# Expert layers: the shared expert's part and the routed blocks as one program part, with the first two blocks transposed inside the shared part

## The diff under test

The two parts of an expert layer become one: `routed_blocks` no longer opens a block of its own but returns one function for each engine, which the shared expert's part calls at its end, so that each engine goes on without a barrier. The PSUM banks and the semaphores of the shared part are used on (`unit(b)` is `b + 8`, counting the shared expert's 8 tiles as units before the blocks), and waits for the shared part's last products stand where memory is used anew. PE transposes the gathered rows of block 0 ahead of the shared expert's last down product, and those of block 1 after it. `end_tables`, which makes `raw_at`, moves forward by one tile on DVE. The clearing of `acc_rows[1]` has a semaphore of its own, and the eighth row buffer is the cleared tile.

```diff
             @block.sync
             def _(sp):
...
                     sp.wait_ge(x_done, t + 1)
                     sp.dma_start(acc_rows[0][t * P:(t + 1) * P, :], m.x[:, t, :]).then_inc(rows_out, 16)
                 sp.dma_start(acc_rows[0][S:S + P, :], m.x[:, 0, :]).then_inc(rows_out, 16)
+                routed.sync(sp)
...
             @block.gpsimd
...
                         ap=token_of[:, n:n + 1].bitcast(U32), axis=0)).then_inc(gathered[0][n], 16)
+                routed.gpsimd(pool)
...
             @block.tensor
...
                     if t == COUNT_AT:
                         count()
                     if t >= 2:
+                        if t == T + 1:
+                            routed.turn_rows(pe, -2, -2)
                         down(t - 2, t % 2)
                 pe.wait_ge(table_done, 3)
                 opening["pe"] = load_at(pe, 0)
+                routed.turn_rows(pe, -1, -1)
+                routed.tensor(pe)
...
             @block.vector
...
                     if t == T - 1:
                         place_experts()
-                    if t == T:
                         end_tables()
                     if t >= 2:
                         add(t - 2, t % 2)
...
-        block = ctx.enter_context(nc.Block())
...
+    def unit(b):
+
+        return b + T
...
+    def turn_rows(pe, b, c):
+        r = (c + 2) % RING
+        pe.wait_ge(gathered[r], gather_count(b, c))
+        if some(b + 1):
+            pe.wait_ge(tx_lo, b + 1)
+        for k in range(KT):
+            last = nc.tensor.transpose(tx[c % 2][:, k * P:(k + 1) * P], rows[r][:, k * P:(k + 1) * P], m.ident[:, :])
+        last.then_inc(tx_done, 1)
...
+        def open_blocks():
+            expert, at = opening["act"]
+            act.wait_ge(raw_ready, expert)
+            act.sem_inc(act_go, 1)
+            for k in range(SPLIT):
+                nc.scalar.copy(w_hi[0][:, k, :], raw_slice(at, k)).then_inc(hi_gu, 1)
+                if k == 0:
+                    turned_hi(-2, -2)
+            turned_hi(-1, -1)
+            act.wait_ge(y_done, T)
+            nc.scalar.copy(down_hi[0][:, :, :], raw_down(at)).then_inc(hi_down, 1)
...
+            if there(n) and n >= FIRST_ROWS:
+                if n == RING - 1:
+                    pool.wait_ge(acc_cleared, 16)
+                if n == IN_XN and m.tables is not None:
+                    pool.wait_ge(y_done, T)
```

More of the change, by code:

```diff
@@ L269, in load_raw @@
             eng.dma_start(raw[:, at + GU_COLS:at + W_COLS], m.dram["w_down"][e]).then_inc(raw_in[slot], 16)
-        with ExitStack() as part:
+        with ExitStack() as banks:
+            part = ExitStack()
             def sb(what, shape, dt=F32):
@@ L275, in pb @@
             def pb(what, shape, dt=F32):
-                return part.enter_context(nc.psum_tensor(f"{name}_{what}", shape, dt))
+                return banks.enter_context(nc.psum_tensor(f"{name}_{what}", shape, dt))
             w_hi, w_lo = (sb(f"w_{what}", [P, W_COLS], F32R) if early is None else early[:, :, :].rearrange("p k w -> p (k w)")
@@ L322, in moe_layer @@
             raw_f = sb("raw_f", [1, NB])
+            part.close()
             turn = [pb(f"turn{s}", [P, CH]) for s in range(2)]
@@ L354, in load_at @@
                 return eng.value_load(raw_at[0:1, b:b + 1], min_val=0, max_val=(RAW - 1) * W_COLS)
-            block = part.enter_context(nc.Block())
+            routed = routed_blocks(m, name, sem, banks, xn_rows, acc_rows, raw, raw_in, load_raw, down_w,
+                                   silu, z, zt_hi, zt_lo, token_of, expert_of, raw_at, first_of, gathered, rows_out, acc_cleared, zeros,
+                                   (gu, y, logits, turn), (gu_done, silu_done, z_done, zt_done, zt_hi_done, zt_lo_done, y_done, x_done),
+                                   opening)
+            block = banks.enter_context(nc.Block())
             @block.sync
@@ L528, in _ @@
                 opening["act"] = act.value_load(expert_of[0:1, 0:1], min_val=1, max_val=E), load_at(act, 0)
+                routed.scalar(act)
             @block.vector
@@ new lines, in _, with __init__, routed_blocks, sb @@
+                routed.vector(dve)
+class Routed:
+    def __init__(self, sync, gpsimd, turn_rows, tensor, scalar, vector):
+        self.sync, self.gpsimd, self.turn_rows, self.tensor, self.scalar, self.vector = sync, gpsimd, turn_rows, tensor, scalar, vector
+def routed_blocks(m, name, sem, ctx, xn_rows, acc_rows, raw, raw_in, load_raw, down_w,
+                  silu, z, zt_hi, zt_lo, token_of, expert_of, raw_at, first_of, gathered, rows_out, acc_cleared, zeros,
+                  banks, unit_sems, opening):
+    nc = m.nc
+    gu, y, tx, tz = banks
+    gu_done, silu_done, z_done, tz_done, tz_hi, tz_lo, y_done, x_done = unit_sems
+    def sb(what, shape, dt=F32):
+        return ctx.enter_context(nc.sbuf_tensor(f"{name}_{what}", shape, dt))
+    if m.tables is not None:
+        perm_row_i, perm_col_i = sb("perm_row_i", [P, H], I32), sb("perm_col_i", [P, KT], I32)
+        perm_row, perm_col = sb("perm_row", [P, H]), sb("perm_col", [P, KT])
+        index_row, index_col = sb("perm_index_row", [P, H]), sb("perm_index_col", [P, KT])
+    out_rows = [m.xn[:, s, :] for s in range(OUTS)]
+    xn_half = m.xn[:, OUTS:T, :].rearrange("p t h -> p (t h)")
+    rows = [xn_half[:, s * ROW:(s + 1) * ROW] for s in range(IN_XN)] + m.in_spare
+    rows += [sb(f"rows{s}", [P, ROW])[:, :] for s in range(len(rows), RING - 1)] + [zeros[:, :]]
+    xt_plain = [xn_half[:, IN_XN * ROW + s * PLAIN * P:IN_XN * ROW + (s + 1) * PLAIN * P].rearrange("p (k c) -> p k c", k=PLAIN)
+                for s in range(2)]
+    w_hi = [sb(f"w_hi_{s}", [P, SPLIT, 2 * FI], F32R) for s in range(2)]
+    w_lo = [sb(f"w_lo_{s}", [P, SPLIT, 2 * FI], F32R) for s in range(2)]
+    def down_buffers(half, early, at):
+        spare = [half[:, k:k + IT, H:2 * H] for k in range(0, KT, IT)]
+        if early is None:
+            return spare + [m.tables.both[:, k:k + IT, :] for k in range(at, at + KT, IT)]
+        flat = early[:, :, :].rearrange("p k w -> p (k w)")
+        return spare[:1] + [flat[:, s * IT * H:(s + 1) * IT * H].rearrange("p (i h) -> p i h", i=IT) for s in range(3)]
+    down_hi = down_buffers(m.xt_hi, m.qkv_hi, 0)
+    down_lo = down_buffers(m.xt_lo, m.qkv_lo, KT)
+    raw_ready, act_go = sem("raw_ready"), sem("act_go")
+    hi_gu, hi_down, lo_gu, lo_down = sem("hi_gu"), sem("hi_down"), sem("lo_gu"), sem("lo_down")
+    gathered, gathered_start = gathered
+    scattered, scattered_start = zip(*[m.gpsimd_dma_semaphore(f"scattered{a}", 16 * len(range(a, NB, 2))) for a in range(2)])
+    tx_done, tx_hi, tx_plain, tx_lo = sem("tx_done"), sem("tx_hi"), sem("tx_plain"), sem("tx_lo")
+    y_out = sem("y_out")
+    SPLIT_AT = PLAIN * 2 * FI
+    def unit(b):
+        return b + T
+    def there(b):
+        return not isinstance(b, int) or 0 <= b < NB
+    def run(eng, step):
+        for b in range(0, 2 * RING):
+            step(b, b)
+        full = (NB - 3) // RING
+        with eng.Fori(2, full) as i:
+            for c in range(RING):
+                step(i * RING + c, c)
+        for b in range(full * RING, NB + 3):
+            step(b, b)
+    def xt(half, s, k):
+        return half[:, k, s * P:(s + 1) * P]
+    def halves(s):
+        return slice(PLAIN, KT), slice(s * P, (s + 1) * P)
+    def sync(sp):
+        def announce(slot, loads):
+            sp.wait_ge(raw_in[slot], loads)
+            sp.sem_inc(raw_ready, 1)
+        def refill(e, slot, loads):
+            end = sp.value_load(first_of[0:1, bass.ds(e - RAW + 1, 1)], min_val=0, max_val=NB)
+            sp.wait_ge(gu_done, unit(end))
+            sp.wait_ge(lo_down, end)
+            load_raw(sp, slot, e + 1)
+            announce(slot, loads)
+        for e in range(EARLY):
+            announce(e, 64 if e == EARLY - 1 else 32)
+        sp.wait_ge(gathered[2], 16 + gathered_start[2])
+        for e in range(EARLY, RAW):
+            load_raw(sp, e, e + 1)
+        for e in range(EARLY, RAW):
+            announce(e, 32)
+        with sp.Fori(1, E // RAW) as i:
+            for s in range(RAW):
+                refill(i * RAW + s, s, i * 32 + (64 if s == EARLY - 1 else 32))
+        for e in range(E // RAW * RAW, E):
+            refill(e, e % RAW, 32 * (e // RAW + 1) + (32 if e % RAW == EARLY - 1 else 0))
+        if m.w_qkv is not None:
+            sp.dma_start(m.w_qkv[:, :, :], m.dram["w_qkv"]).then_inc(m.early_in, 16)
+        if m.tables is not None:
+            sp.wait_ge(y_done, T)
+            sp.dma_start(perm_row_i[:, :], m.dram["perm"].rearrange("(a h) -> a h", a=1).broadcast_to([P, H])).then_inc(m.early_in, 16)
+            sp.dma_start(perm_col_i[:, :], m.dram["perm_col"]).then_inc(m.early_in, 16)
+            sp.dma_start(index_row[:, :], m.dram["index_row"].rearrange("(a h) -> a h", a=1).broadcast_to([P, H])).then_inc(m.early_in, 16)
+            sp.dma_start(index_col[:, :], m.dram["index_col"]).then_inc(m.early_in, 16)
```

(179 more changed lines are left out.)

304 lines of the change are left out of this document (22 added, 282 removed).

## The computation

```python
def _L0_ffn_ref(hidden_states, gate_w, bias, Wg, Wu, Wd, Sg, Su, Sd):
    x = hidden_states.reshape(-1, 512)                       # 1024 tokens
    scores = jax.nn.sigmoid(x @ gate_w.T) + bias             # 16 experts
    topk_w, topk_idx = jax.lax.top_k(scores, 4)
    topk_w = topk_w / (jnp.sum(topk_w, axis=-1, keepdims=True) + 1e-20)
    cw = jnp.sum(jax.nn.one_hot(topk_idx, 16, dtype=x.dtype) * topk_w[..., None], axis=1)
    g = jnp.einsum('th,eih->eti', x, Wg)
    u = jnp.einsum('th,eih->eti', x, Wu)
    z = jax.nn.silu(g) * u
    zw = z * cw.T[:, :, None]
    out = jnp.einsum('eti,ehi->th', zw, Wd)
    out = out + jax.nn.silu(x @ Sg.T) * (x @ Su.T) @ Sd.T    # the shared expert
    return out

x = x + 0.5 * _L0_ffn_ref(_layernorm(x), ...)
x = x + _L0_attn_ref(_layernorm(x), ...)
x = x + 0.5 * _L0_ffn_ref(_layernorm(x), ...)
...
```

## Where the time went without the edit

| what | us |
|---|---|
| time, median of 3 runs | 1228.31 (1227.65 to 1229.86) |
| the profiled execution's span | 1223.0 |
| PE busy | 1087.7 (89%) |
| DVE busy | 903.5 (74%) |
| ACT busy | 705.3 (58%) |
| POOL busy | 535.2 (44%) |
| first expert layer: last use of PE in the first part, first in the second | 65.89, 69.62 |
| second expert layer: the same | 741.33, 745.08 |
| first layer: the pair of L846 products of block 1, at 78.24 | 1.02 |
| first layer: DVE's low half of block 1's weights (L990) ends | 76.93 |

### Its profile

The page is one execution under the profiler, slowest core; times in us unless marked ns, Lnnn a source line. Parts: engine busy times, 40 slices in busy tenths (PEclk is TensorE's granted clock), DMA queues, the critical chain, the costliest instruction groups (busy, mean ns, idle before and its releaser), DMA issues. The chain is left out here.

```text
span 1223.0 us, 20034 instructions
## 1 busy us (share of the span) xinstructions
PE 1087.7 (89%) x5654; PEld 711.9 (58%) x5655; DVE 903.5 (74%) x1777; ACT 705.3 (58%) x1224; POOL 535.2 (44%) x526
## 2 busy tenths in 40 slices
PE   5989999999296899999999798999999939888598
PEld 4857777777183233333335685777777725466454
DVE  6978888887576888888853687888888855535632
ACT  4157888887243277777774325887778715324152
POOL 4337666665656133332221433666666563230200
PEclk9989999999697599999999898999999968989799
DMA  9467989764715301111100466799975480000001
GB/s 347 145 242 194 253 232 266 189 108 64 216 39 152 62 20 33 46 40 38 13 2 1 173 242 235 193 239 262 275 158 106 62 223 1 1 1 1 0 1 69
DMA packets 61655, 151.14 MB, mean 124 GB/s; under 512 B 11072, under 2 KB 15872, under 8 KB 57088
## 3 DMA queue, kind: packets, MB, share of 16 engines
q1 hardware_dynamic: 38064, 95.77, 23.5%
q0 software_dynamic: 21056, 50.07, 21.1%
q10 hardware_dynamic: 2448, 4.26, 0.9%
HBM read 104.89 MB, written 44.97 MB: 123 GB/s over the span
## 5 line engine op out<-in xcount | busy, mean ns | idle before, releaser
L830 POOL DMA_INDIRECT moe_acc_rows<-xn,moe_token_of x94 | 207.4, 2207 | 147.5 <-ACT xn L935 126.5
L990 DVE TENSOR_TENSOR moe_w_lo<-moe_raw,moe_w_hi 128x1536 fp32r<-128x1536 f32 x92 | 161.9, 1760 | 59.9 <-ACT moe_w_hi L924 57.8
L2068 ACT ACTIVATE causal_prob<-causal_sc 128x512 f32<-128x512 f32 (+3 forms) x384 | 165.9, 491 | 60.8 <-PE causal_sc L1941 58.6
L924 ACT CAST moe_w_hi<-moe_raw 128x1536 fp32r x92 | 135.8, 1476 | 76.3 <-issue 76.3
L854 PE MATMUL moe_gu<-moe_w_hi,xt_hi 128*128 128x512 f32 x282 | 150.0, 532 | 0.6 <-DVE moe_w_lo L990 0.6
L1922 PE MATMUL causal_mx<-ks,causal_qs 96*128 96x512 bf16 (+3 forms) x384 | 131.4, 356 | 9.3 <-DMA causal_qs<-causal_parts 3.0
L1941 PE MATMUL causal_sc<-causal_qs,ks 99*128 99x512 bf16 (+3 forms) x384 | 121.3, 335 | 3.9 <-ACT causal_prob L2068 1.8
L854 PE MATMUL moe_gu<-moe_w_hi,xt_lo 128*128 128x512 f32 x282 | 112.2, 398 | 0.0
L854 PE MATMUL moe_gu<-moe_w_lo,xt_hi 128*128 128x512 f32 x282 | 111.3, 395 | 0.0
L1870 POOL TENSOR_SCALAR_AFFINE_SELECT causal_prob<-causal_prob 128x512 f32<-128x512 f32 x64 | 40.9, 638 | 155.8 <-ACT causal_prob L2068 155.8
L846 PE MATMUL moe_gu<-moe_raw,xn 128*128 x188 | 98.0, 603 | 3.3 <-ACT moe_w_hi L907 1.8
(11 more groups left out here) (341 smaller groups left out, 2675.3 us busy)
## 6 DMA issues: line engine op xcount, KB each, us to landing
moe_raw<-in_w_gu SPq DMA_DIRECT2D x34, 1024.0 KB
moe_raw<-in_w_down SPq DMA_DIRECT2D x34, 512.0 KB
causal_qs<-causal_parts SPq DMA_DIRECT2D x48, 128.0 KB, 3.6
moe_acc_rows<-moe_zeros SPq DMA_DIRECT2D x2, 2304.0 KB
moe_acc_rows<-x SPq DMA_DIRECT2D x18, 256.0 KB
moe_xn_rows<-xn SPq DMA_DIRECT2D x2, 2048.0 KB, 10.3
x<-moe_acc_rows SPq DMA_DIRECT2D x16, 256.0 KB, 6.8
xn<-moe_acc_rows ACTq DMA_DIRECT2D x16, 256.0 KB, 8.0
```

The source lines that it names most:

```text
L830: pool.indirect_dma_start(acc_rows[a], bass.IndirectOffsetOnAxis(ap=token_of[:, b - 3:b - 2].bitcast(U32), axis=0), out_rows[(b - 3) % OUT ...
L924: nc.scalar.copy(w_hi[1 - s][:, :, :], raw[:, bass.ds(at + SPLIT_AT, GU_COLS - SPLIT_AT)].rearrange("p (k n) -> p k n", k=SPLIT)).then_inc ...
L990: nc.vector.tensor_tensor(w_lo[1 - s][:, :, :], raw[:, bass.ds(at + SPLIT_AT, GU_COLS - SPLIT_AT)].rearrange("p (k n) -> p k n", k=SPLIT), ...
L2068: nc.scalar.activation(prob[u % PROBS][:, h, o:CH], sc[(u * QPK + h) % BANKS][:, o:CH], ACT.Exp, scale=SCALE).then_inc(exp_done, 1)
```

## Expected

The prediction took only the two seams to change, bounded by the chain from the first gather to ACT's cast: 2 x (0.2 - 0.6) = -0.8 us, with a little off for an early gather, gives 1227.2 us, range 1223.7 to 1229.8.

## Timing with the edit

The edit cost 0.60% of the run time.

The changed kernel takes 1235.73 us (median of 4 runs, 1234.78 to 1236.78), the kernel before 1227.98 us in the same comparison. The ratio is 1.0060, with a 95% interval of 1.0045 to 1.0074: slower by 7.75 us.

A forecast was written before the change was run, and what follows sets the result against it.

The forecast's parts named there:

- What still gates the cast: At each seam: ACT's cast still waits for SP's announcement behind the last add; down product first would be 1 to 2 us less.
- The sum of that chain: First expert layer's seam: 66.4 + 0.6 + 1.64 + 0.73 + 0.9 puts the cast at 70.3 us, against 70.13.
- the landing: First gather at the seam: its data was estimated to land at 66.4 us, from the DMA flow; its issue ends at 64.34.
- The down product at half the clock: Shared expert's last down product: priced at 1.64 us (64.25 to 65.89) in the chain to the cast.
- The clock: Block 0: PE's work around 67 to 69.5 us may keep its clock up; at most 1.2 us, half a chance, 0.6 a layer.
- The blocks after it are not touched: Routed blocks behind each seam: claimed unchanged, as only the two seams between shared part and routed blocks change.

## Looking back

### Why the prediction was wrong

The forecast was 1227.2 us, no change that can be told; the kernel took 1235.73 us, 7.75 us or 0.60% more.

The main cause is the order of two steps on PE. The transposes of block 0's gathered rows stand ahead of the shared expert's last down product, so that product waits for a gather, and everything behind it waits too: DVE's last add, SP's stores of x, SP's announcement of the weights and ACT's first cast. With the down product put first, and nothing else altered, the kernel took 1226.78 us, 8.9 us less (1227.3 us and 8.4 less when 12 runs with 32 bytes of padding added are counted in). With the transposes of two blocks ahead of the product instead of one, it took 1238.75 us.

- **What still gates the cast: right.** It was said that the first cast of block 0's weights hangs on SP's announcement, behind the last add, that the down product gives nearly all of the barrier's time back by waiting for the gather, and that with the down product first it would have been 1 to 2 us less. Measured, the cast came 2.87 and 1.58 us earlier with that order. The changed kernel's timeline names SP as the releaser of the cast, after 8.29 us of idle ACT, and the DMA as the releaser of the transposes, after 2.44 us of idle PE.
- **The sum of that chain: the step that failed first.** It forecast the cast at 70.3 us against 70.13 before. Counted from the 64 small products that place the tokens, the cast came at 12.34 and 11.45 us, against 10.76 and 10.51 before: 1.58 us late in the first expert layer and 0.94 in the second, where 0.2 was forecast for each. In the first layer the forecast chain (10.9 us on this count) was short by 1.44 us: the down product took 2.64 us where 1.64 was put (1.00), the transposes started 0.45 us later than the landing that was taken, SP needed 1.09 us for its issues where 0.9 was put (0.19), and the transposes in front of the product took 0.2 us less. So the largest term that was put too small is the down product. In the second layer of that trace the product took its 1.64 us, and SP needed 1.38 us. The landing had been taken at 66.4 us, on the strength of summed traffic. From the end of the gather's issue (63.63 + 1.43) to the transposes are 2.5 us for 0.27 MB, in the other trace 2.3 us. The Trainium skill, "DMA: Bandwidth & Descriptors", section "Anatomy of one DMA", gives about 2.0 us fixed plus the bytes at 436 GB/s, most of the fixed part the receipt of the last byte; that is an estimate of 2.6 us, and this trace's 2.5 us agrees; how the fixed part is made up no run here shows.
- **The down product at half the clock: missed.** It was priced at 1.64 us. In one trace the granted clock fell at 68.3 us, inside the product of the first layer, which took 2.64 us (67.99 to 70.63), and in the second layer it fell only behind the product. In the other trace it fell in front of or inside both, which took 2.91 and 2.60 us. The clock was thought of only as something to be won.
- **The clock: a gain of up to 1.2 us a layer was given half a chance; little of it came, and over the whole kernel the clock was lower.** From the cast to block 1's first product the changed kernel took 7.41 and 8.33 us in one trace and 8.64 and 7.42 in another (8.11 and 8.47 before), a gain of 0.34 us on average where 0.6 was forecast. But its mean granted clock is 0.932 to 0.936 in all 5 executions, against 0.933 to 0.941 (mean 0.938) in 36 of the kernel before, and 0.939 to 0.941 in 9 of 10 with the down product first. By the means, 0.934 and 0.940, about 2 x 0.006 x 1230 = 15 us more pass at 1.2 GHz instead of 2.4 GHz than with the down product first; the clock's record has 158.1 and 163.8 us at half clock in the two traces of the changed kernel, 146.8 with the down product first, and 146.8 and 157.0 in two traces of the kernel before. Near the two seams it has 13.7 and 17.1 us, against 10.2 us with the down product first and 13.7 in the kernel before. The rest stands in other stages: 81.9 and 78.5 against 75.1 us in attention and the second router, 62.5 and 68.3 against 61.4 in the last three. The Trainium skill, "TensorE: Matmul & The Clock Gate", section "The HAM clock gate", says that the clock is halved unless recent activity releases it and that its phase varies from run to run; two traces of the kernel before, with 54.6 and 64.9 us at half clock in the last three stages and 3.7 us apart there, agree.
- **"The blocks after it are not touched": wrong in the second expert layer.** Its 46 blocks after the first take 1.63 us more. Each product from the low half of the weights takes 396 ns for 390 before, and the spacing to the next one is 233.6 for 227.7 ns, which is half of the 35 ns a block; most of the rest stands behind the products from the high half. The same 1.6 us came in every kernel that has the change's buffers and banks, also with the barrier kept and the transposes behind it, and never in the first layer. A shift of the weights by 32 bytes, back to multiples of 64, did not take it away (1.86 us). So this term comes with what those kernels share, the new places of buffers, the banks and the semaphores used on; which of these is open.
- **The table of weight places, made a tile earlier on DVE: not priced.** It stands in front of the low half of `z` that the last down product needs. With the barrier kept the last add ended at 8.41 us on the same count, 7.25 before: 1.2 us, which the barrier, and in the changed kernel the gather, hide.

The sum for one of two traces of the changed kernel against a typical one of the kernel before: seams 0.98 and 0.89 us, second layer's blocks 1.63, start 0.83, attention and the second router 2.52, last stages 0.40, together 7.3 us; in the other trace 2.52, 0.96, 1.62, 0.15, 1.04 and 0.64, together 7.0 us (0.02 of each sum is the first layer's blocks). So 3.5 and 5.1 us are seen at the seams and in the blocks. The other 3.8 and 1.8 us lie in stages where the change alters no step, and have other sizes each time; the start's 0.83 us is matmuls of the first router that stood 0.43 instead of 0.23 us apart for longer, and the kernel with the down product first has 1.15 us of it. Undoing the order took 8.9 us off the median, but the traces show only 4.3 and 5.9 us of that at the seams. The remainder goes with the lower clock: in the 36 executions of the kernel before, 0.001 less of mean clock goes with 0.65 us more. By this estimate the 0.0055 between the changed kernel and the one with the down product first are 3.6 us, and 7.9 to 9.5 us in all. The same estimate gives 2.3 of the 7.75 us over the kernel before, and leaves about 5.3 us at equal clock, near the 3.5 and 5.1 us seen. It is a correlation, and why a later seam should lower the clock in stages after it was not shown.

What the barrier's removal is worth did show once the order was mended. Beside the same kernel with the barrier kept (1228.82 us), the one without it and with the down product first took 1226.78 us, with the cast 1.40 and 0.39 us earlier and block 1 1.87 and 0.45 us earlier; with the padding added it took 1228.04 us, so the seams show the gain more surely than the total does. Against the kernel before, whose median was 1227.96 us, that is no clear difference (ratio 0.9994, 0.9981 to 1.0007), as the second layer's blocks cost 1.6 us.

### What to carry to other kernels

When work for the next stage is pulled forward on an engine that runs in order, put it behind whatever the rest of the kernel waits for, and ahead of it only if its input has surely landed: an early transpose of data still in flight is a barrier with another name. Take a gather's landing as issue end plus the time that another gather of its size is seen to take, not from the traffic. And where a fused program part changes the places of buffers, look at the period of the steady loop too: 0.035 us a block is invisible at the seam and adds up to 1.6 us.

### What the runs showed of the hardware

The same product, same shape, same clock, took 390 ns in the kernel before and 395 to 396 ns in all five kernels that have the change's places of buffers, banks and semaphores, only in one of two expert layers (1.61 to 1.86 us over the layer); shifting the weights by 32 bytes to a multiple of 64 did not help, and the cause is open. And a short wait in front of PE can cost twice: behind a wait of 2.44 us for a gather, and 0.7 us of work, the clock fell inside the very product that the kernel waited for, 2.64 us for 1.64, and with a wait of 2.19 us it had fallen before the product, which took 2.91 us. It need not: behind a wait of 2.25 us in the second layer the product ran at the full clock in 1.64 us. Nor does it take one long wait: with the down product first the clock fell at 72.4 us, where the waits before it were 0.93, 1.61 and 1.51 us, with PE at work between them.
